# Another placing of the segments in the four engine lists of a two-stream transformer kernel

### What does this kernel compute?

```python
# layer 0, x is the stream, state and the later contexts come from ctx_2048
xn = ln(x); sx = shift(xn) - xn
t = tanh((xn + sx * maa_x) @ maa_w1)                  # five mixes of 32
x5 = xn + sx * (maa_stack + t @ maa_w2)               # w, k, v, r, g
w = exp(-exp(time_decay + tanh(x5_w @ decay_w1) @ decay_w2))
r, k, v, g = x5_r @ Wr.T, x5_k @ Wk.T, x5_v @ Wv.T, silu(x5_g @ Wg.T)
for t in range(64):                                   # per head, 8 x 8 state
    a = k[t][:, None] * v[t][None, :]
    att[t] = r[t] @ (u * a + s);  s = a + w[t][:, None] * s
x = x + groupnorm(att) * g @ Wo.T
xn2 = ln(x); sx2 = shift(xn2) - xn2
x = x + sigmoid((xn2 + sx2*maa_r) @ Wr2.T) * (square(relu((xn2 + sx2*maa_k) @ Wk2.T)) @ Wv2.T)
# layer 1: 32 query heads on 8 key heads of 8, additive mask, then + x and layer norm
x = ln(softmax(q(x) @ k(ctx).T * scale + mask) @ v(ctx) @ Wo + bo + x) * gamma + beta
# layer 2: 16 heads of 16, masked keys, then the MLP
h = x + softmax(mask(q(ln(x)) @ k(ctx).T * scale)) @ v(ctx) @ cproj
x = h + gelu(ln(h) @ fc_w) @ proj_w
# layer 3: the keys are ctx and x together (128), then rms norm and the MLP
o = softmax(mask(q(x) @ k([ctx, x]).T / 16)) @ v([ctx, x]) @ out_w + x
out = x + gelu(rmsnorm(o) @ mlp_w1) @ mlp_w2
```

### Which lines change?

Only the four lists change; no instruction is added or taken away, save table loads of ScalarE, which are put in where the list calls for another set of functions. On PE the first mixing product of layer 0 (y_maa) goes from behind step 4 of attention 1 to behind step 8, and the products that follow it are spread over steps 11 to 13 and behind; the four projections follow each other ahead of layer 2's values. In attention 2 single steps stand between the scans and rounds on DVE, the column sums 0 and 1 come after step 3, and y_bonus comes after x_out2 on both PE and DVE. The group norm's y_var moves up by one part of x_proj, y_wo goes ahead of the new keys of layer 3 (x_k3), and y_turn2 goes from ahead of attention 3 to behind its step 2 on PE, and on ACT and DVE behind steps 8 and 9, with the two mixes behind it. ACT computes q of layer 3 ahead of its keys, the two norms of x_out1 behind three projections, and y_rr between parts of the last MLP. POOL has the third and fourth product ahead of x_q2.

```diff
@@ -85,37 +85,39 @@
 
 ORDERS = {
     "PE": [
-        "x_turn2", "x_qkv1", "y_turn", *steps_of(1, 0, 4), "y_maa", "y_x5 0", *steps_of(1, 5, 7), "y_x5 1",
-        "y_x5 2", *steps_of(1, 8, 8), "y_proj 0", *steps_of(1, 9, 9), "y_x5 3", "y_x5 4", *steps_of(1, 10, 10),
-        "x_half1", *steps_of(1, 11, 13), "x_out1", "y_proj 1", "y_proj 2", "x_k2", "y_proj 3", "y_proj 4",
-        *parts_of("x_v2", 0, 1), "x_turn3", "y_rep 0", "x_q2", "y_proj 5", *steps_of(2, 0, 0), "y_rep 1",
-        *steps_of(2, 1, 2), "y_rep 2", "y_col 0", *steps_of(2, 3, 4), "y_col 1", "y_rep 3", *steps_of(2, 5, 7),
-        "y_bonus", *steps_of(2, 8, 8), "x_half2", "x_out2", "y_col 2", "y_col 3", "x_turn4", "y_mean",
-        *parts_of("x_fc", 0, 3), *parts_of("x_proj", 0, 2), "y_var", "x_proj 3", "x_kc3", "x_turn5", "x_k3",
-        "y_wo", "x_q3", *parts_of("x_v3", 0, 1), "y_turn2", *steps_of(3, 0, 10), "x_half3",
-        *steps_of(3, 11, 13), "x_out3", "y_kk", "y_rr", "x_turn6", "y_kv", *parts_of("x_m1", 0, 3),
+        "x_turn2", "x_qkv1", "y_turn", *steps_of(1, 0, 8), "y_maa", *steps_of(1, 9, 10), "y_x5 0", "y_x5 1",
+        "y_x5 2", "x_half1", *steps_of(1, 11, 11), "y_x5 3", *steps_of(1, 12, 12), "y_proj 0", "y_x5 4",
+        *steps_of(1, 13, 13), "x_out1", "y_proj 1", "y_proj 2", "y_proj 3", "y_proj 4", "x_v2 0", "x_k2",
+        "x_v2 1", "x_turn3", "y_rep 0", "x_q2", "y_proj 5", *steps_of(2, 0, 1), "y_rep 1", *steps_of(2, 2, 2),
+        "y_rep 2", *steps_of(2, 3, 3), "y_col 0", "y_col 1", "y_rep 3", *steps_of(2, 4, 8), "x_half2", "x_out2",
+        "y_bonus", "y_col 2", "y_col 3", "x_turn4", "y_mean", *parts_of("x_fc", 0, 3),
+        *parts_of("x_proj", 0, 1), "y_var", *parts_of("x_proj", 2, 3), "x_kc3", "x_turn5", "y_wo", "x_k3",
+        "x_q3", *parts_of("x_v3", 0, 1), *steps_of(3, 0, 2), "y_turn2", *steps_of(3, 3, 12), "x_half3",
+        *steps_of(3, 13, 13), "x_out3", "y_kk", "y_rr", "x_turn6", "y_kv", *parts_of("x_m1", 0, 3),
         *parts_of("x_m2", 0, 3),
     ],
     "ACT": [
-        "x_turn2", "y_norm", "x_qkv1", "y_turn", *steps_of(1, 0, 3), "y_maa", *steps_of(1, 4, 10), "y_proj 0",
-        *steps_of(1, 11, 13), "x_out1", "y_proj 1", "x_norm1", "y_proj 2", "y_proj 3", "y_proj 4", "x_k2",
-        *parts_of("x_v2", 0, 1), "y_rep 0", "x_turn3", "y_proj 5", "x_q2", "y_rep 1", *steps_of(2, 0, 0),
-        "y_rep 2", *steps_of(2, 1, 5), "y_rep 3", *steps_of(2, 6, 8), "x_out2", "x_turn4", "y_mean",
-        *parts_of("x_fc", 0, 3), "y_var", "y_gate", "x_turn5", "x_k3", "x_q3", "y_wo", *parts_of("x_v3", 0, 1),
-        "y_turn2", *steps_of(3, 0, 13), "x_out3", "y_kk", "y_rr", "x_turn6", *parts_of("x_m1", 0, 3),
+        "x_turn2", "y_norm", "x_qkv1", "y_turn", *steps_of(1, 0, 8), "y_maa", *steps_of(1, 9, 11), "y_proj 0",
+        *steps_of(1, 12, 13), "y_proj 1", "y_proj 2", "y_proj 3", "x_out1", "x_norm1", "y_proj 4", "x_k2",
+        *parts_of("x_v2", 0, 1), "x_turn3", "y_rep 0", "y_proj 5", "x_q2", "y_rep 1", *steps_of(2, 0, 2),
+        "y_rep 2", "y_rep 3", *steps_of(2, 3, 8), "x_out2", "x_turn4", "y_mean", *parts_of("x_fc", 0, 3),
+        "y_var", "y_gate", "x_turn5", "y_wo", "x_q3", "x_k3", *parts_of("x_v3", 0, 1), *steps_of(3, 0, 8),
+        "y_turn2", *steps_of(3, 9, 13), "x_out3", "y_kk", "x_turn6", *parts_of("x_m1", 0, 1), "y_rr",
+        *parts_of("x_m1", 2, 3),
     ],
     "DVE": [
-        "x_turn2", "y_norm", "y_norm1", *steps_of(1, 0, 3), "y_shift", *steps_of(1, 4, 4), "y_x5 0",
-        *steps_of(1, 5, 9), "y_x5 1", "y_x5 2", *steps_of(1, 10, 13), "y_x5 3", "y_x5 4", "x_out1", "x_norm1",
-        "x_norm2", "y_rep 0", "y_scan 0", "y_ruk", "y_scan 1", "y_silu", *steps_of(2, 0, 1), "y_rep 1",
-        "y_scan 2", "y_scan 3", *steps_of(2, 2, 3), "y_rep 2", "y_scan 4", *steps_of(2, 4, 4), "y_scan 5",
-        *steps_of(2, 5, 8), "y_rep 3", "y_scan 6", "y_scan 7", "y_bonus", "x_out2", "x_norm3", "y_att",
-        "y_mean", "y_var", "x_proj", "y_gate", "y_wo", "y_norm2", "x_k3", *steps_of(3, 0, 13), "y_turn2",
-        "y_mix_k", "y_mix_r", "x_out3", "x_norm4", "y_kv", "x_m2",
+        "y_norm", "y_norm1", "x_turn2", *steps_of(1, 0, 7), "y_shift", *steps_of(1, 8, 8), "y_x5 0", "y_x5 1",
+        *steps_of(1, 9, 10), "y_x5 2", "y_x5 3", *steps_of(1, 11, 13), "y_x5 4", "x_out1", "x_norm1", "x_norm2",
+        "y_rep 0", "y_scan 0", "y_ruk", "y_scan 1", "y_silu", *steps_of(2, 0, 1), "y_rep 1", "y_scan 2",
+        *steps_of(2, 2, 2), "y_scan 3", "y_rep 2", *steps_of(2, 3, 3), "y_scan 4", "y_scan 5",
+        *steps_of(2, 4, 5), "y_rep 3", *steps_of(2, 6, 6), "y_scan 6", "y_scan 7", *steps_of(2, 7, 8), "x_out2",
+        "y_bonus", "x_norm3", "y_att", "y_mean", "y_var", "y_gate", "x_proj", "y_wo", "y_norm2", "x_k3",
+        *steps_of(3, 0, 9), "y_turn2", "y_mix_k", *steps_of(3, 10, 10), "y_mix_r", *steps_of(3, 11, 13),
+        "x_out3", "x_norm4", "y_kv", "x_m2",
     ],
     "POOL": [
-        "x_turn2", "x_qkv1", "y_x5 0", "y_x5 1", "y_x5 2", "y_x5 3", "y_x5 4", "x_k2", "y_p 0", "y_p 1", "x_q2",
-        "y_p 2", "y_p 3", "y_p 4", "y_p 5", "y_p 6", "y_p 7", "x_fc", "x_k3", *steps_of(3, 1, 1),
+        "x_turn2", "x_qkv1", "y_x5 0", "y_x5 1", "y_x5 2", "y_x5 3", "y_x5 4", "x_k2", "y_p 0", "y_p 1",
+        "y_p 2", "y_p 3", "x_q2", "y_p 4", "y_p 5", "y_p 6", "y_p 7", "x_fc", "x_k3", *steps_of(3, 1, 1),
         *steps_of(3, 3, 3), "x_out3", "y_kk",
     ],
 }
```

### Where does the old version spend its time?

One profiled execution on the slowest core, in us unless ns is written; L12 is line 12 of the kernel. 1 busy time (PEld: TensorE's weight loads), 2 busy tenths in 40 slices (PEclk: granted clock), 3 DMA queues, 4 the chain that ended last, 5 costly groups with the idle time before them and its releaser, 6 DMA issues.

```text
span 2550.4 us, 44898 instructions
## 1 busy us (share of the span) xinstructions
PE 2167.0 (85%) x15620; PEld 1493.6 (59%) x15620; DVE 1271.8 (50%) x2611; ACT 1233.1 (48%) x2522; POOL 629.9 (25%) x557
## 2 busy tenths in 40 slices
PE   4688988888888888988888888888988898888877
PEld 3356655665666656655665566556665565666555
DVE  1474454536445464454546455564454536545432
ACT  2345545445554545545445454545545445554443
POOL 3231231313212231231313213231231313212211
PEclk8699999999999999999999999999999999999989
DMA  6000000000000000000000000000000000000000
GB/s 182 11 8 5 18 5 17 3 5 17 6 18 1 16 8 5 18 6 18 2 10 12 6 18 1 18 6 5 18 6 18 2 5 18 6 18 1 5 1 5
DMA packets 82574, 34.76 MB, mean 14 GB/s; under 512 B 61892, under 2 KB 81640, under 8 KB 82408
## 3 DMA queue, kind: packets, MB, share of 16 engines
q1 hardware_dynamic: 80676, 30.85, 4.8%
q10 hardware_dynamic: 1732, 1.27, 0.2%
HBM read 27.91 MB, written 4.19 MB: 13 GB/s over the span
## 4 chain that ended last, share of the span: by engine, by line
PE 50%; issue 25%; DVE 16%; ACT 5%; POOL 4%; DVEq 0%; POOLq 0%; ACTq 0%
PE bank L1092 22%; PE bank L1443 5%; DVE mx L1725 4%; PE bank L1242 3%; PE bank L1360 3%; DVE scan L1662 3%; PE bank L1316 3%; PE bank L1480 2%; PE bank L1385 2%; PE bank L1145 2%; DVE scan L1652 2%; POOL b_tok L717 1%; DVE probs L1729 1%; PE bank L1114 1%; PE bank L1322 1%
## 5 line engine op out<-in xcount | busy, mean ns | idle before, releaser
L757 POOL TENSOR_TENSOR arena<-arena,head 128x512 f32<-128x512 f32 (+1 forms) x128 | 158.0, 1260 | 607.3 <-ACT arena L826 348.7
L1725 DVE TENSOR_REDUCE mx<-bank 128x8 f32<-128x512 f32 (+1 forms) x320 | 219.1, 685 | 167.2 <-PE bank L1360 101.8
L955 ACT ACTIVATE probs<-probs 128x512 f32<-128x512 f32 x320 | 201.1, 628 | 196.1 <-DVE probs L1729 195.9
L1242 PE MATMUL bank<-ident,probs 128*128 128x128 f32 x1280 | 211.6, 289 | 74.6 <-ACT probs L955 58.3
L1242 PEld LDWEIGHTS bank<-ident,probs 128*128 128x128 f32 x1280 | 145.3, 145 | 220.4 <-issue 160.6
L826 ACT ACTIVATE probsT<-bank 128x512 f32<-128x512 f32 x320 | 188.3, 589 | 145.4 <-PE bank L1242 143.5
L732 POOL TENSOR_TENSOR scan<-scan,rT 128x512 f32<-128x512 f32 x128 | 180.0, 1416 | 240.1 <-DVE scan L1662 240.1
L1729 DVE TENSOR_TENSOR probs<-bank,mx 128x512 f32<-128x512 f32 x320 | 221.2, 691 | 27.6 <-DVE mx L1725 3.6
L805 ACT ACT_TABLE_LOAD x146 | 187.3, 1283 | 14.8 <-issue 12.2
L1716 DVE TENSOR_TENSOR b_tok<-bank,b_tok 128x512 f32<-128x512 f32 x64 | 44.1, 689 | 245.0 <-PE bank L1443 223.8
L1662 DVE TENSOR_TENSOR_SCAN scan<-decay,scan 128x520 f32<-128x520 f32 x128 | 163.2, 1296 | 0.0
(11 more groups left out here) (239 smaller groups left out, 4225.7 us busy)
## 6 DMA issues: line engine op xcount, KB each, us to landing
Kaug<-in_mask_Bx1xSxS_ff SPq DMA_DIRECT2D x64, 128.0 KB, 2.7
x_tok<-in_x SPq DMA_DIRECT2D x16, 256.0 KB, 2.7
ctx_tok<-in_ctx SPq DMA_DIRECT2D x16, 256.0 KB, 2.7
out<-b_tok SPq DMA_DIRECT2D x16, 256.0 KB, 2.2
m_w<-in_L_xattn_mlp_w SPq DMA_DIRECT2D x2, 1024.0 KB
fc_w<-in_L_xattn_fc_w SPq DMA_DIRECT2D x1, 1024.0 KB
proj_w<-in_L_xattn_proj_w SPq DMA_DIRECT2D x1, 1024.0 KB
crow<-in_ctx SPq DMA_DIRECT2D x32, 4.0 KB
```

The source lines that it names most:

```text
L955: act.activation(slot, slot, ACT.Exp).then_inc(sig[f"exp{layer}"], 1)
L1242: ins = pe.transpose(bank("T", layer, n)[:, m * P:(m + 1) * P], probs[n % 3][:, m * P:(m + 1) * P], ident[:])
L1725: dve.tensor_reduce(top, scores, AX, ALU.max).then_inc(sig["vector_step_x"], own_x.one())
```

### What were the times without the change?

| what | value |
|---|---|
| median of 3 executions | 2547.53 us (2546.75 to 2556.09) |
| the profiled execution, its time / its span | 2552.11 us / 2550.4 us |
| granted TensorE clock, mean | 0.965 |
| PE busy | 2167.0 us (85%) |
| DVE busy | 1271.8 us (50%) |
| ACT busy | 1233.1 us (48%) |
| POOL busy | 629.9 us (25%) |
| POOL product of a scanned half with r (L732), mean of one | 1416 ns |
| DVE scan of a half (L1662), mean of one | 1296 ns |
| one pass of the loop (the same POOL addition in the chain of waits at 1000.50 and at 1153.14) | 152.64 us |

### Faster or slower?

The edit saved 1.7% of the run time.

The kernel after takes 2511.68 us (median of 4 executions, 2509.41 to 2514.28) against 2551.81 us for the kernel before in the same comparison; the ratio is 0.9831, with a 95% interval of 0.9808 to 0.9854. That is about 40 us, or 1.7%, less. The profiled executions have spans of 2512.6 and 2550.4 us. The instructions are the same but for table loads of ScalarE: 131 instead of 146, since y_rr now runs in the middle of the last MLP, whose table holds its function too.

What follows compares the result with a forecast made beforehand. PE, busy for 85% of the span, was taken to set the pace. Terms of -0.9, -0.5 and -0.7 sum to -2.1 us a pass, about -31 us over 15 passes, giving 2518 us, range 2490 to 2552.

Steps and rivals of the forecast that it cites:

- Attention 1: In attention 1, filled waits of PE less the longer wait for the mix: net about -0.9 us a pass.
- The waits for the tanh: In attention 1, steps 9 and 10 on PE after the mixing product fill the wait of 0.80 us.
- the normalised heads: In attention 1, the projection and the last mix before step 13 fill most of PE's wait of 0.68 us.
- the wait for the mix: In attention 1, PE's wait of 0.58 us grows by about 0.5, as DVE shifts only after its last softmax step.
- Attention 2: In attention 2, where DVE is packed and sets the end, moving y_bonus gives net -0.5 us a pass.
- The extra product leaving DVE's chain: End of attention 2: taking y_bonus from ahead of the norm's first addition takes 0.6 us off DVE's chain.
- The wait for POOL ahead of column sum 1: In attention 2, column sum 1 must wait for POOL's product, so the new order of steps and scans counts as nothing.
- Layer 3: In layer 3, filled waits less the delay of the first scores by ScalarE: net -0.7 us a pass.
- The product with Wo: In layer 3 on PE, it fills the wait of 0.69 us in front of the new keys.
- The turning of the second norm: In layer 3, its 0.66 us leaves the stretch ahead of attention 3 and falls into the wait of 0.80.
- the new wait of 0.70 for ScalarE's values: In layer 3, ScalarE's last values delay the first scores, giving back all but a little of the moved turning.
- The strongest way to end slower: Attention 2: ScalarE's round 3 hangs on POOL; two products of 1.42 us join the path, +1.2 a pass, some 2566 us; slower 0.12.

### Why was the prediction right in size and direction, and which of its terms were not?

The forecast was 2518 us, in the range 2490 to 2552, with 0.72 on faster; the kernel took 2511.7 against 2551.8. The main cause of the gain is the new order of layer 3: put alone on the kernel before, it gave about 30 of the 40 us (ratio 0.989), by shorter waits of PE in each pass and by fewer stretches of half clock. The reasoning of the forecast was that PE sets the pace, that no work is added, and that the waits filled less the waits opened give -2.1 us in each of 15 passes. That holds for the order: summing the stages of a pass at full clock gives -0.40 in attention 1, +0.35 in the projections, -0.35 up to attention 2, -0.21 in it, -0.96 up to attention 3 and -0.42 in it, together -1.99. The sum came out by luck, through errors that cancel, and the clock's share was not in it:

- **Attention 1 was forecast at -0.9 and gave -0.1.** The waits for the tanh (0.80) and for the normalised heads (0.68) were filled, as said, and the wait for the mix grew from 0.58 to 0.80 where 0.5 more was feared. But with the mixing products gone from between the score steps new waits of 0.35 for ScalarE and 0.19 for DVE stand in each pass, and PE's own busy time there rose from 25.28 to 25.55 us, so the attention gained only 0.4 us. The projections behind it then took 12.21 us instead of 11.86 with no wait in either. There the two halves of layer 2's values, whose weights are 128*64, are parted by its keys, whose weights are 128*128, and such a change of form costs PE: 1.88 and 1.88 us for the halves against 3.60 together before, and 1.92 for the keys against 1.73 for such a product among its kind, which makes the 0.35. With the new order of attention 1 and the projections alone on the kernel before, the ratio was 0.9997 (0.9974 to 1.002). The step that failed is the count of filled waits as gains without summing PE's own time in the new order and the waits that open behind the moved products.
- **Attention 2 was forecast at -0.5 and gave -0.56 at full clock**, with the ratio 0.997 when made alone, but only 0.2 of it by the stated way. The extra product leaving DVE's chain was worth less than its 0.6, since the addition behind it then waited 0.46 for PE. The other 0.35 came ahead of the stage: ScalarE turns the tokens before it prepares the state row, and PE's wait for them fell from 0.63 to 0.28. The wait for POOL ahead of column sum 1 (1.83 us) opened as foreseen; at full clock the stage did not get longer with it (23.42 against 23.63 us).
- **Layer 3 was forecast at -0.7 and gave -1.38.** With this part alone the kernel took 2524.6 us, ratio 0.989 (0.9854 to 0.9926): it is the main cause of the measured gain, 30 of 40 us. Of these some 21 are order (1.38 in each of 15 passes); its stages also lay only 1.25 us a pass above the shortest, where it had been 1.90. The product with Wo in the wait of 0.69 us gave 13 us when it alone was exchanged (ratio 0.9948), 0.49 a pass by the stage, or 7 us, and the rest by fewer half-clock stretches. The turning of the second norm left the stretch ahead of the attention and cost nothing inside it, and the new wait of 0.70 for ScalarE's values took about as much as it was said to; all in all the stage ahead of the attention gave 0.96 where some 0.7 was forecast. The step that failed here is that one move was left out of the sum: the first half of layer 3's output product went from behind step 10 to behind step 12 of the attention. It fills a wait of 0.81 for DVE, the wait for ScalarE ahead of it grew from 0.33 to 0.82, and attention 3 became 0.42 us shorter. That whole difference stands in its end, from the start of the transposes that wait for DVE's heads to the next stage (6.59 us before, 6.18 after); the move was not run alone.
- **The granted clock was in no term.** A pass of the middle became 2.90 us shorter, and the order accounts for 2.0 of them. A pass before took 153.09 us on average against 151.19 at full clock throughout; a pass after took 150.19 against about 149.2 (its own shortest stages, with the 23.42 us that attention 2 took at full clock in the same order). So some 0.9 us a pass, 12 to 14 us in all, are half-clock stretches saved: those in the group norm's mean, the first MLP product and attention 3 are gone (1.3 us a pass), and attention 2 has more of them (0.9 instead of 0.6). That the stretches in these three stages hang on PE's waits was shown by filler: with products of constants in the waits of the kernel before, they ran at full clock in all 15 passes, what lay above the shortest stages fell from 1.90 to 0.35 us a pass, and the kernel was 0.3% faster with 101 us more of PE work. It is not so for every order: with the new order of attention 1 alone or of attention 2 alone this excess was 2.3 and 2.4 us a pass in the profiled executions. The Trainium skill says in "TensorE: Matmul & The Clock Gate", section "HAM oscillation — how this bites in real kernels", that a loop whose PE waits for a DMA between bursts is put back to half rate again and again, and advises to restructure that loop so that PE stays busy. The traces agree in kind, in three stages but not in all: attention 3 had a granted clock of 0.81 in one window before and full clock in each pass with filler, while attention 2 with the MLP product still had 0.90 in one window of the filled kernel. They do so at shorter waits: the case told in the Trainium skill waits 3 to 5 us at a time, and here PE had waited 0.92 and 0.80 us ahead of that fall.

The strongest way to end slower was that ScalarE, preparing a state row ahead of an attention step, hangs on a column sum that hangs on POOL. The wait came about (ScalarE idle for 2.59 us ahead of that row, PE for 1.83 ahead of the sum), but at full clock the stage was no longer than before. In each of the passes a stretch of half clock now stands in this stage, which costs about 0.9 us. It starts at the end of that wait, but filling the wait did not lower the mean (24.33 us with and 24.34 without), so it is not shown that the wait is what calls it forth.

What stays open: the three parts alone give ratios whose product is 0.986, the whole 0.983 with an interval up to 0.9854. The rest, some 7 us, was not traced. It is within the interval of the layer 3 part (0.9854 to 0.9926), and the time ahead of the first attention of the loop, which holds the loading, was from 120.3 to 128.1 us in the eight profiled executions (122.8 before, 128.1 after). Open is also what sets the places of the half-clock stretches in the kernel after, which follow each other at 150.2 us.

### What carries over to other kernels?

Where one engine is busy for 85% and the rest is short waits, put independent work into those that recur in each pass, and start with places where a whole product fits in front of a consumer: one exchange of two entries gave 0.5%, somewhat more than half of it by the order itself. Sum the engine's own time in the new order as well as its waits, since parting products of one form by one of another form cost 0.35 us a pass here, nearly all that the filled waits of attention 1 brought. Read many passes and not one, with the shortest apart from the mean, for the difference between the two is the clock's, and it was about a third of what a pass gained here.

### What did the runs show of the hardware?

- TensorE's half-clock stretches do not need a long halt: before the change PE was busy for 85% of the span, and still single passes took up to 3.8 us more in one stage (attention 3 at 26.65 instead of 22.89 us, granted clock 0.81 in that window). Just ahead of that fall PE had waited 0.92 and 0.80 us; at half clock it was then busy for all of 10 us.
- Work without any use can pay: 101 us more of PE busy time with a time 0.3% shorter (ratio 0.9953 to 0.9986), by filler in the waits of the kernel before.
- Products of different forms cost PE time between each other, without any wait: 0.35 us for one product with 128*128 weights put between two groups with 128*64 weights.
- A filler must be measured too: six float32 products of 128 columns by 256 took 2.79 us from the first start to the next instruction's, longer than the wait of 1.83 us that they were to fill; the stage took 23.68 us with them at full clock and 23.42 without.
- The passes of the kernel after came out alike, 149.95 to 150.55 us, each with one stretch of half clock in the same stage, and the stretches start 150.2 us apart; those of the kernel before spread from 151.2 to 155.3 (13 passes of the middle of each).
